# Two joints of a token stage re-ordered, and the head of a sampling stage prepared in another order, in an eight-core DCNv3, attention and MoE kernel

## The chip, the cores and the metric

The kernel runs on 8 NeuronCores of one Trainium2 chip. Each core takes one of the eight images; no core waits for another. The metric is device time in microseconds (us) of the slowest core. TensorE is PE, VectorE is DVE, ScalarE is ACT, GpSimd is POOL and SyncE is SP; each runs its own instruction list in order and waits for others through semaphores. cN is the N-th chunk of a loop.

## The reference

Per image of 56x56x64 in float32: a DCNv3 block (layer norm, depthwise 3x3 convolution, offsets and softmax masks for 16 groups and 9 points, bilinear sampling, output projection, MLP), then an attention in which every token attends over its own 64 features, then a mixture of 8 experts with two chosen for each token. Cut to what matters:

```python
xp = x @ inp_w.T + inp_b
x1 = depthwise3x3(x) + dw_b
off = (x1 @ off_w.T + off_b).reshape(N, H, W, G, P, 2)
m = softmax((x1 @ mask_w.T + mask_b).reshape(N, H, W, G, P), axis=-1)
sampled = grid_sample_bilinear(img(xp), grid(off))
dcn = (sampled * m).sum(points) @ out_w.T + out_b
y = x + dcn                       # dcnv3 ran on layer_norm(x)
x = y + gelu(layer_norm(y) @ fc1_w.T + fc1_b) @ fc2_w.T + fc2_b
t = tokens(x); z = ln(t)
Q, K, V = z @ Wq.T + bq, z @ Wk.T + bk, z @ Wv.T + bv
scores = einsum('bti,btj->btij', Q, K) * scale
t = t + einsum('btij,btj->bti', softmax(scores), V)
z = ln(t)
probs = softmax(z @ gate_w + gate_b); top2 = top_k(probs, 2)
for e in range(8):
    out += weight(top2, e) * (gelu(z @ W1[e] + b1[e]) @ W2[e] + b2[e])
return t + out
```

## The kernel before

Every order below is written out by hand, engine by engine; nothing is re-ordered by a scheduler. An engine that waits holds up all that stands behind it in its list.

**Sampling stage** (`conv_stage`). The tokens are cut into NBLK = 7 blocks of 3 or 4 tiles and G = 16 groups, so 112 "units" (block, group). For each tile of a unit PE multiplies the table `tab` with x weights `hx` (`tile`, L512, 9 points), and DVE multiplies by y weights and reduces (L840). Behind that stand, per unit: SP's spread of x positions (`ab<-px_dram`), ACT's `dx_abs` and `last_third` on x (L621, L629) and `dy_abs`, `dy_hat` on y (L611, L615), DVE's `x_weights` (L794), and POOL's `distances` (y distances for unit u+2, L881), `weights` (y weights times mask for unit u+1, L905) and `collect`. Each block needs its positions, and these need the depthwise convolution `x1` of its tokens. Block 0 gets that from DVE (`first_taps`); all later blocks get it from POOL: 9 taps for each half image row block, `add_tap` (a product, L930, and a sum, L933). POOL makes EARLY_TAPS = 10 taps ahead of the loop, 8 of them (FIRST_TAPS) ahead of the distances of units 0 and 1, and TAPS_PER_GROUP = 2 at the end of each unit. PE's `positions(1, ...)` (L475 to L486) waits for `2 * taps_until(1)` steps, which is 18 taps, and stands in PE's list among the tiles of the unit with g = 4 of block 0; an assert at L330 says that the taps made by then are enough.

The head of this stage: SP loads the image in two parts and then ten constants on one semaphore, `s_const`. DVE makes statistics and normalised rows (`statistics`, `scales`, `normalized`, L684 to L717), PE transposes rows and makes table and positions in `early_order` (L344), ACT copies and pads them. ACT's `mask_exp(0)`, `dy_abs(0)`, `dy_hat(0)` stand at set places of `early_order`.

**Token stage** (`token_stage`). NTB = 7 token tiles b (4 columns of 128 tokens each, the last 1). A pipelined loop over t makes output projection, norm "h", MLP, and norm "n" (`norm_first`, `norm_second` on DVE with POOL's `rstd` between; `n_transposes` on PE; `nt` copies on ACT). `xn` has two slots: norm "h" writes slot 0, "n" slot 1. Then 49 attention units n in groups q of GU = 4: `prepare(q)` and `first_diagonals` on DVE (for q = 0; POOL's `diagonal(q)` for the others) make `qd`; PE `scores(n)`, ACT `exps(n)`, PE `sums`, DVE `collect(n)`, then `attend(q)`, PE `permute(q)`. Last the MoE loop over chunks c = 0 to 6 and experts e = 0 to 7: PE `hidden` for two experts, ACT `hidden_gelu`, DVE `gated` (times the gate rows that came by DMA), PE `expert` into `moe_ps`, ACT `moe_copy`, PE `out_transposes`, DVE `finish`. Beside it, ahead by a chunk or two, runs the routing: `norm_first/second("c", c)`, `c_transposes`, `c_copy`, `gate`, `gate_first`, `gate_exp`, `gate_second`, `gate_transposes`, `gate_copies`, and SP's store and spread of the gates (`gates<-g_dram`, `gt_f<-g_dram`). ACT needs one function table for exp and another for gelu, so each `gate_exp` in the loop stands between two table loads. The constants T_AT, L_AT, O_AT, W_AT (L1138) say at which e a step stands in PE's and ACT's lists.

```python
            for c in range(NTB + 1):          # DVE before
                for e in range(E):
                    if e == 0 and 1 <= c + 2 < NTB:
                        norm_first("c", c + 2)
```

## Time and profile before

| what | us |
|---|---|
| median of three runs (lowest, highest) | 1329.87 (1328.45, 1331.12) |
| the profiled execution's own time | 1331.78 |
| its span, core 5, the slowest | 1330.0 |
| spans of the eight cores | 1316.7 to 1330.0 |
| PE busy in the span | 1202.2 (90%) |
| DVE, ACT, POOL busy | 1135.7, 1041.4, 700.9 |

The span runs from the first to the last instruction of core 5; 1.78 us of the profiled execution lie around it. Times in rows count from the span's start. On core 5 the sampling stage's units fill about 50 to 975, the output projection and MLP the time to about 1044, the attention units to about 1208, the MoE loop the rest.

### The profile page before, as it was taken

Reading aid. Unit: us, or ns where it says so; the run is one execution under the profiler, and the core shown is the slowest. Engines: PE = TensorE matmul, PEld = TensorE weight load, DVE = VectorE, ACT = ScalarE, POOL = GpSimd, SP = SyncE. Lnnn points to the kernel's source line nnn. Section 1 sums busy time; section 2 is a strip of 40 time slices with the busy share of each in tenths; the row PEclk is TensorE's granted clock in tenths of the full one; section 3 lists DMA queues with packets and bytes.
Section 4 is the critical chain, followed back from the end, with each engine's and each line's share of the span. In section 5 each row is a group of like instructions: output and inputs, shape, how many; then the busy total and the mean of one; then the engine's idle time right before and its main releaser. Section 6 shows DMA issues by size and latency. Waiting matters only on the chain. (4 is left out here: it accounts for less than half of the span.)

```text
span 1330.0 us, 26005 instructions; the slowest of 8 cores (1316.7 to 1330.0 us)
## 1 busy us (share of the span) xinstructions
PE 1202.2 (90%) x9169; PEld 987.6 (74%) x9169; DVE 1135.7 (85%) x4090; ACT 1041.4 (78%) x1090; POOL 700.9 (53%) x867
## 2 busy tenths in 40 slices
PE   5798889899999899899999999999988799987997
PEld 2788888888888888898989898999976333323443
DVE  7699999999989998999999998999976587878663
ACT  3798898898897988899898888999933677764554
POOL 1899987777777764544555454555543132321000
PEclk9999999999999999999999999999977699997998
DMA  1888897798999999899989789899910000002444
GB/s 34 195 231 214 221 234 235 209 224 217 220 240 214 224 218 231 211 222 229 232 221 223 186 200 234 232 237 258 243 36 1 0 1 1 1 1 65 133 138 141
DMA packets 67995, 226.31 MB, mean 170 GB/s; under 512 B 24193, under 2 KB 26331, under 8 KB 67859
## 3 DMA queue, kind: packets, MB, share of 16 engines
q1 hardware_dynamic: 67864, 224.64, 67.1%
q8 instruction: 73, 1.20, 0.4%
q14 instruction: 58, 0.48, 0.1%
HBM read 221.09 MB, written 3.53 MB: 169 GB/s over the span
## 5 line engine op out<-in xcount | busy, mean ns | idle before, releaser
L512 PE MATMUL t_ps<-tab,hx 112*124 112x116 f32 (+1 forms) x7200 | 844.8, 277 | 64.6 <-DVE acc L840 48.6
L512 PEld LDWEIGHTS t_ps<-tab,hx 112*124 112x124 f32 (+1 forms) x7200 | 816.0, 191 | 101.6 <-DVE acc L840 80.0
L840 DVE CUSTOM_DVE_ANT_0 t_ps<-t_ps,hy 124x261 f32<-124x261 f32 (+1 forms) x1600 | 637.1, 460 | 61.0 <-PE t_ps L512 60.5
L621 ACT ACTIVATE ab<-ab,hat_bias 112x1488 f32<-112x1488 f32 (+1 forms) x336 | 461.3, 1407 | 50.4 <-DMA ab<-px_dram 49.0
L881 POOL TENSOR_TENSOR dy<-iota_y,py 128x522 f32<-128x522 f32 x224 | 221.2, 988 | 299.3 <-DVE hx L794 299.2
L840 DVE DVE_READ_ACCUMULATOR2_ANT acc<- 124x1 f32 (+1 forms) x1600 | 223.3, 140 | 0.0
L905 POOL TENSOR_TENSOR hy<-dy,mask 128x522 f32<-128x522 f32 x224 | 213.5, 974 | 6.0 <-ACT dy L615 4.1
L794 DVE TENSOR_SCALAR hx<-ab 112x1488 f32<-112x1488 f32 (+1 forms) x224 | 207.7, 927 | 8.5 <-ACT ab L621 8.4
L629 ACT ACTIVATE hx<-ab 112x1488 f32<-112x1488 f32 (+1 forms) x112 | 147.1, 1314 | 13.1 <-PE t_ps L512 13.0
L1432 ACT ACTIVATE e<-s_ps 128x1024 f32<-128x1024 f32 x98 | 95.1, 1023 | 39.0 <-PE s_ps L1196 39.0
L611 ACT ACTIVATE dy<-dy 128x1044 f32<-128x1044 f32 (+1 forms) x112 | 108.7, 970 | 12.4 <-POOL dy L881 12.1
L615 ACT ACTIVATE dy<-dy 128x1044 f32<-128x1044 f32 (+1 forms) x112 | 110.0, 983 | 3.6
L1812 POOL TENSOR_TENSOR qd<-zq,slot 128x512 f32<-128x512 f32 x45 | 45.5, 1042 | 108.5 <-DVE zq L1629 108.5
L1798 POOL TENSOR_TENSOR stat<-stat,half_power 128x4 f32<-128x4 f32 (+1 forms) x21 | 21.0, 1001 | 120.8 <-DVE stat L1581 120.8
L1196 PE MATMUL s_ps<-qd,kst 32*128 32x512 f32 x392 | 76.0, 673 | 6.5 <-POOL qd L1812 4.5
L933 POOL TENSOR_TENSOR x<-x,tap_product 64x224 f32<-64x224 f32 x96 | 67.0, 698 | 7.5
L1432 ACT ACTIVATE he<-fc_c,w_1b 128x512 f32<-128x512 f32 (+1 forms) x56 | 34.2, 640 | 39.9 <-PE fc_c L1196 39.8
L1718 DVE TENSOR_TENSOR he<-he,gates 128x512 f32<-128x512 f32 (+1 forms) x56 | 33.2, 630 | 37.0 <-ACT he L1432 21.3
L1196 PEld LDWEIGHTS s_ps<-qd,kst 32*128 32x128 f32 x392 | 23.3, 193 | 51.7 <-issue 27.7
L930 POOL TENSOR_TENSOR tap_product<-xpad,dw_taps 64x224 f32<-64x224 f32 x96 | 59.2, 617 | 4.0
L1643 DVE TENSOR_TENSOR y<-a_ps,slot 128x512 f32<-128x512 f32 x49 | 33.7, 687 | 29.0 <-PE a_ps L1196 29.0
L1196 PE MATMUL a_ps<-e,vst 128*32 128x512 f32 x392 | 54.3, 626 | 0.3 <-issue 0.3
(163 smaller groups left out, 904.0 us busy)
## 6 DMA issues: line engine op xcount, KB each, us to landing
ab<-px_dram SPq DMA_DIRECT2D x192, 651.0 KB, 7.3
ab<-px_dram SPq DMA_DIRECT2D x144, 504.0 KB, 6.6
gates<-g_dram SPq DMA_DIRECT2D x28, 512.0 KB, 7.3
px_dram<-px_raw SPq DMA_DIRECT2D x4, 279.0 KB
x_in<-in_x_dram SPq DMA_DIRECT2D x6, 128.0 KB, 8.6
s_in<-samp_dram SPq DMA_DIRECT2D x6, 128.0 KB, 9.1
out_dram<-o_sb SPq DMA_DIRECT2D x6, 128.0 KB, 7.6
px_dram<-px_raw SPq DMA_DIRECT2D x3, 216.0 KB
```

Of the source, the lines that this page charges most:

```text
L512: i = nc.tensor.matmul(t_ps[0:m, n % 2, p, 0:YC], hx[:, g % 2, first:first + m], tab[:, g * YC:(g + 1) * YC], start=True, stop=True)
L611: nc.scalar.activation(dy_of(u), dy_of(u), ACT.Abs).then_inc(s_da, 1)
L615: nc.scalar.activation(dy_of(u), dy_of(u), ACT.Relu, scale=-1.0, bias=1.0).then_inc(s_dr, 1)
L621: nc.scalar.activation(v, v, ACT.Abs, bias=hat_bias[:, 0:1]).then_inc(s_ab, 1)
L629: nc.scalar.activation(third(hx, u, 2), third(ab, u, 2), ACT.Relu, scale=-1.0, bias=1.0).then_inc(s_hxa, 1)
L794: V.tensor_scalar(third(hx, u, k), third(ab, u, k), 1.0, 0.0, ALU.subtract, ALU.min).then_inc(s_hx, 1)
L840: i = V.tensor_tensor_reduce(out=tv, in0=tv, in1=hy[0:m, g % 2, l], scale=1.0, scalar=0.0, op0=ALU.mult, op1=ALU.add, accum_out=acc[0:m, g ...
L881: i = Q.tensor_tensor(dy_of(u)[:, at], iota_y[0:LT, :].unsqueeze(1).unsqueeze(1).to_broadcast([LT, n, P, RY]), of_block(py, u)[:, at], ALU ...
L905: i = Q.tensor_tensor(hy[:, u % 2, at], dy_of(u)[:, at], of_block(mask, u)[:, at], ALU.mult)
L933: Q.tensor_tensor(dst, dst, over_tokens(vec[:, 2:3]) if k == 0 else product, ALU.add).then_inc(s_tap, 1)
L1196: return nc.tensor.matmul(dst, lhs, rhs, start=start, stop=stop, **kw)
L1432: return nc.scalar.activation(dst, src, f, **kw)
```

## The change

It has two parts of the sampling stage's head and four of the token stage.

1. `ident` and `vec` are loaded first, on a semaphore of their own (`s_first`); PE's and ACT's first steps wait for that, and for the other eight constants only from the table on.
2. DVE's `statistics(1)` is cut in `squares(1)`, ahead of `first_taps`, and `variance(1)`, behind it. ACT's `sqrt(1)`, `mask_exp`, `dy_abs(0)`, `dy_hat(0)` and DVE's `mask_sum` take other places. POOL: 2 taps, distances of unit 0, 6 taps, distances of unit 1, weights of unit 0; so 8 early taps in place of 10.
3. `xn` gets a third slot, norm "n" alternates between two, and `prepare(0)` and `first_diagonals` move between the two norms of n(6). `first_diagonals` signals after its first unit; PE's `scores(0)` waits for that alone, and for the last tokens' keys from row group 2 on.
4. Norm c1, `gate_second(0)` move into the units; PE and ACT take `gate_transposes(0)`, `hidden(0, 1)`, `c_transposes(1)` and their copies ahead of the loop.
5. In the MoE loop the norm of c+2, its transposes and the gate of c+1 get new places on all engines (T_AT, L_AT, W_AT; `gate_exp` at e 1 in place of 3).

```diff
-        CONSTS = 16 * 10
+        CONSTS, FIRST_CONSTS = 16 * 8, 16 * 2
...
-        TAPS_PER_GROUP, FIRST_TAPS, EARLY_TAPS = 2, 8, 10
+        TAPS_PER_GROUP, FIRST_TAPS, EARLY_TAPS = 2, 2, 8
...
-            for dst, src in ((ident[:], d["c_ident"]),
-                             (hat_bias[:], d["c_hat_bias"]),
+            for dst, src in ((ident[:], d["c_ident"]), (vec[:], d["w_vec"])):
+                sp.dma_start(dst, src).then_inc(s_first, 16)
+            for dst, src in ((hat_bias[:], d["c_hat_bias"]),
...
-            pe.wait_ge(s_const, CONSTS)
-            pe.wait_ge(s_zero, 6)
+            pe.wait_ge(s_first, FIRST_CONSTS)
             for kind, k in early_order:
                 if kind == "rows":
                     rows(k)
                 elif kind == "table":
+                    if k == 0:
+                        pe.wait_ge(s_const, CONSTS)
+                        pe.wait_ge(s_zero, 6)
                     table(k)
...
-            act.wait_ge(s_const, CONSTS)
+            act.wait_ge(s_first, FIRST_CONSTS)
...
-                        sqrt(1)
+                        act.wait_ge(s_const, CONSTS)
...
                     table_rows(k)
+                    if k == 2:
+                        sqrt(1)
...
-                if (kind, k) == ("rows", BPI - 1):
+                if (kind, k) == ("rows", BPI - 2):
                     mask_exp(0)
-                elif (kind, k) == ("table", 3):
+                elif (kind, k) == ("rows", BPI - 1):
                     dy_abs(0)
                     dy_hat(0)
...
-            statistics(1)
+            squares(1)
             dve.wait_ge(s_const, CONSTS)
             dve.wait_ge(s_zero, 6)
             first_taps()
+            variance(1)
             scales(1)
...
             for i in range(FIRST_TAPS):
                 add_tap(i)
-            for u, part in ((0, 0), (0, 1), (1, 0), (1, 1)):
-                distances(u, None, part)
+            for part in range(2):
+                distances(0, None, part)
             for i in range(FIRST_TAPS, EARLY_TAPS):
                 add_tap(i)
+            for part in range(2):
+                distances(1, None, part)
...
-        T_AT, L_AT, O_AT, W_AT = 0, 1, 4, 5
+        T_AT, L_AT, O_AT, W_AT = 7, 0, 4, 4
...
+                if n == 0:
+                    pe.wait_ge(s_tsf, NTB)
+                    pe.wait_ge(s_thf, NTB)
+                    pe.wait_ge(s_qf, 1)
+                elif k == 0 or n == 1:
                     pe.wait_ge(s_qd, q + 1)
-                if n == 0:
-                    pe.wait_ge(s_nt, NTB)
                 for r in range(4):
+                    if n == 0 and r == 2:
+                        pe.wait_ge(s_g1, 2 * NTB)
+                        pe.wait_ge(s_nt, NTB)
...
+            gate_transposes(0)
             sums(NU - 1)
+            hidden(0, 0)
             permute(NG - 2)
-            hidden(0, 0)
-            gate_transposes(0)
             permute(NG - 1)
+            hidden(0, 1)
+            c_transposes(1)
...
+            gate_copies(0)
             A(unread[:], half_power[:, 0:1], ACT.Gelu)
-            gate_copies(0)
+            hidden_gelu(0)
+            c_copy(1)
...
-                    if e == 3 and c + 1 < NTB:
+                    if e == 1 and c + 1 < NTB:
                         gate_exp(c + 1)
...
-                    wait(dve, s_tn, b)
-                    slot_of = 1
+                    wait(dve, s_tn, b - 1)
+                    slot_of = 1 + b % 2
...
                 if t - 4 == NTB - 1:
+                    dve.wait_ge(s_late, LATE_CONSTS)
+                    prepare(0)
                     norm_second("n", NTB - 1)
+                    first_diagonals()
...
                 if n == L_UNIT + 1:
                     gate_first(0)
-                if n == L_UNIT + 2:
                     gate_second(0)
...
+                if n == T_UNIT - 1:
+                    norm_first("c", 1)
+                if n == T_UNIT:
+                    norm_second("c", 1)
             collect(NU - 1)
...
-            norm_first("c", 1)
-            norm_second("c", 1)
             for c in range(NTB + 1):
                 for e in range(E):
-                    if e == 0 and 1 <= c + 2 < NTB:
+                    if e == 1 and c + 2 < NTB:
...
                         norm_first("c", c + 2)
-                    if e == 1 and 1 <= c + 2 < NTB:
+                    if e == 3 and c + 2 < NTB:
                         norm_second("c", c + 2)
-                    if e == 1 and c + 1 < NTB:
+                    if e == 0 and c + 1 < NTB:
                         gate_first(c + 1)
-                    if e == 3 and c + 1 < NTB:
+                    if e == 2 and c + 1 < NTB:
                         gate_second(c + 1)
```

On POOL, the end of the work ahead of the loop before: a tap is L930 and L933, the y distances of units 0 and 1 are the four rows L881, the y weights of unit 0 L905.

```order
L881 TENSOR_TENSOR dy<-iota_y,py 128x522
L881 TENSOR_TENSOR dy<-iota_y,py 128x261
L881 TENSOR_TENSOR dy<-iota_y,py 128x522
L881 TENSOR_TENSOR dy<-iota_y,py 128x261
L930 TENSOR_TENSOR tap_product<-xpad,dw_taps 64x224
L933 TENSOR_TENSOR x1<-x1,tap_product 64x224
L930 TENSOR_TENSOR x1<-xpad,dw_taps 64x224
L933 TENSOR_TENSOR x1<-x1,vec 64x224
L905 TENSOR_TENSOR hy<-dy,mask 128x522
L905 TENSOR_TENSOR hy<-dy,mask 128x261
```

The distances have eight taps ahead of them, and two taps stand between them and the weights. The same engine's rows from its first tap on, in the change (a tap is L947 and L950, distances are L898):

```order
L947 TENSOR_TENSOR x1<-xpad,dw_taps 64x224
L950 TENSOR_TENSOR x1<-x1,vec 64x224
L947 TENSOR_TENSOR tap_product<-xpad,dw_taps 64x224
L950 TENSOR_TENSOR x1<-x1,tap_product 64x224
L898 TENSOR_TENSOR dy<-iota_y,py 128x522
L898 TENSOR_TENSOR dy<-iota_y,py 128x261
L947 TENSOR_TENSOR tap_product<-xpad,dw_taps 64x224
L950 TENSOR_TENSOR x1<-x1,tap_product 64x224
```

The distances of unit 0 moved up behind two taps; five more taps, the distances of unit 1 and the weights of unit 0 follow, and two taps fewer are made ahead of the loop.

On DVE, the joint from the MLP to the attention units: `zq` is the end of `prepare(0)`, `qd` is `first_diagonals`, and norm "n" writes `xn2`, 128x256 for tile 5 and 128x64 for tile 6. Before:

```order
L1629 TENSOR_TENSOR zq<-m_a,m_b 128x256
L1635 TENSOR_TENSOR qd<-zq,slot 128x512 x4
L1599 TENSOR_TENSOR xn2<-xc2,stat2 128x256
L1612 TENSOR_TENSOR u<-ub,tm2 128x64
L1573 TENSOR_REDUCE stat2<-u 128x1
L1575 SCALAR_TENSOR_TENSOR xc2<-stat2,u 128x64
L1577 TENSOR_TENSOR xsq2<-xc2 128x64
L1579 TENSOR_REDUCE stat2<-xsq2 128x1
L1581 TENSOR_SCALAR stat2<-stat2 128x1
L1599 TENSOR_TENSOR xn2<-xc2,stat2 128x64
```

In the change (the six rows from `k_ext` to `zq` are `prepare(0)`):

```order
L1605 SCALAR_TENSOR_TENSOR xc2<-stat2,u 128x64
L1607 TENSOR_TENSOR xsq2<-xc2 128x64
L1609 TENSOR_REDUCE stat2<-xsq2 128x1
L1611 TENSOR_SCALAR stat2<-stat2 128x1
L1650 TENSOR_REDUCE k_ext<-kq 128x4
L1651 TENSOR_REDUCE k_ext<-kq 128x4
L1653 TENSOR_SCALAR k_cut<-k_ext,split 128x8
L1655 TENSOR_TENSOR m_a<-kq,k_cut 128x256
L1656 TENSOR_TENSOR m_b<-kq,k_cut 128x256
L1659 TENSOR_TENSOR zq<-m_a,m_b 128x256
L1629 TENSOR_TENSOR xn2<-xc2,stat2 128x64
L1665 TENSOR_TENSOR qd<-zq,slot 128x512 x4
```

The norm of tile 5 and the first half of that of tile 6 now stand ahead of `prepare(0)`, and the last row of the norm of tile 6 stands between it and `qd`.

On ACT, one turn of the MoE loop, where `he` is `hidden_gelu`, `mo` is `moe_copy` of the chunk before, `ge` is `gate_exp`, `nt_c` is `c_copy`. Before:

```order
L1432 ACTIVATE nt_c<-misc 128x256
L1432 ACTIVATE he<-fc_c,w_1b 128x512 x2
L1432 ACTIVATE mo<-moe_ps 128x512
L1432 ACTIVATE he<-fc_c,w_1b 128x512
L1432 ACT_TABLE_LOAD
L1432 ACTIVATE ge<-gl 128x32
L1432 ACT_TABLE_LOAD
L1432 ACTIVATE he<-fc_c,w_1b 128x512 x2
```

In the change:

```order
L1460 ACTIVATE nt_c<-misc 128x256
L1460 ACTIVATE he<-fc_c,w_1b 128x512 x2
L1460 ACT_TABLE_LOAD
L1460 ACTIVATE ge<-gl 128x32
L1460 ACT_TABLE_LOAD
L1460 ACTIVATE he<-fc_c,w_1b 128x512
L1460 ACTIVATE mo<-moe_ps 128x512
L1460 ACTIVATE he<-fc_c,w_1b 128x512 x2
```

The two table loads and the exp moved from behind the fourth gelu of a chunk to ahead of its third, and so ahead of `moe_copy`.

## Rows read from the trace of the kernel before

Rows of a timeline give start and length in us, engine, line, operation, out<-in, shapes and count; in brackets the idle time of the engine just before and what ended it.

**Rows 1.** The page's slices of the granted clock, and its costliest group.

```profile
PEclk9999999999999999999999999999977699997998
...
L512 PE MATMUL t_ps<-tab,hx 112*124 112x116 f32 (+1 forms) x7200 | 844.8, 277 | 64.6 <-DVE acc L840 48.6
```

**Rows 2.** Timeline of PE, head.

```profile
13.04 0.63 PE L458 MATMUL t_ps<-ident,x_in 112*64 112x112 f32 x2 [13.04 <-DMA x<-in_c_aug_dram]
```

**Rows 3.** Timeline of DVE, head.

```profile
10.69 1.30 DVE L715 TENSOR_TENSOR x_in<-xc,stat 112x128 f32<-112x128 f32 x6
...
56.09 0.44 DVE L840 CUSTOM_DVE_ANT_0 t_ps<-t_ps,hy 128x261 f32<-128x261 f32 x1
```

**Rows 4.** Timeline of POOL, head and block 0.

```profile
33.38 0.66 POOL L930 TENSOR_TENSOR x<-xpad,dw_taps 64x224 f32<-64x224 f32 x1 [26.40 <-ACT xpad L558]
...
45.06 3.40 POOL L881 TENSOR_TENSOR dy<-iota_y,py 128x522 f32<-128x522 f32 x4
...
84.83 1.08 POOL L881 TENSOR_TENSOR dy<-iota_y,py 128x522 f32<-128x522 f32 x1
...
91.72 1.08 POOL L881 TENSOR_TENSOR dy<-iota_y,py 128x522 f32<-128x522 f32 x1
```

**Rows 5.** Timeline of ACT, head.

```profile
46.87 0.86 ACT L611 ACTIVATE dy<-dy 128x783 f32<-128x783 f32 x1 [5.05 <-POOL dy L881]
```

**Rows 6.** Timeline of PE, block 0 and a later stop.

```profile
87.44 1.00 PE L485 MATMUL ring<-x,w_pos 68*72 68x496 f32 x2
...
178.89 9.74 PE L512 MATMUL t_ps<-tab,hx 112*124 112x116 f32 x72 [1.52 <-DVE acc L840]
```

**Rows 7.** Windows of core 5: length, busy PE, PEld, DVE, ACT, POOL, PEclk, DMA, GB/s.

```profile
182.00:184.00 2.00, 2.00 (x12) 2.00 (x12) 2.00 (x9) 2.00 (x2) 1.01 (x2) 0.53 0.98 239
184.00:186.00 2.00, 2.00 (x21) 2.00 (x20) 1.34 (x8) 2.00 (x3) 1.26 (x2) 1.00 0.70 169
```

**Rows 8.** Timeline of DVE, MLP to attention units.

```profile
1030.99 0.42 DVE L1599 TENSOR_TENSOR xn<-xc,stat 128x256 f32<-128x256 f32 x1 [5.69 <-PE tr_n L1201]
...
1035.46 0.42 DVE L1620 TENSOR_REDUCE k_ext<-kq 128x4 f32<-128x256 f32 x1 [1.69 <-ACT kq L1432]
...
1037.82 2.50 DVE L1635 TENSOR_TENSOR qd<-zq,slot 128x512 f32<-128x512 f32 x4
```

**Rows 9.** Timeline of PE, MLP to attention units.

```profile
1040.71 0.69 PE L1196 MATMUL tr_n<-ident,xn 128*64 128x128 f32 x2 [5.12 <-DVE xn L1599]
...
1044.59 2.09 PE L1196 MATMUL s_ps<-qd,kst 32*128 32x512 f32 x8 [0.56 <-ACT nt L1432]
```

**Rows 10.** Timeline of PE, attention units to MoE loop.

```profile
1220.71 1.22 PE L1196 MATMUL misc<-ident,xn 128*128 128x128 f32 x4 [4.59 <-DVE xn L1599]
1222.41 1.03 PE L1196 MATMUL misc<-w_gate,nt_c 128*128 128x16 f32 x4 [0.47 <-ACT nt_c L1432]
1223.37 2.08 PE L1196 MATMUL fc_c<-nt_c,w 64*128 64x256 f32 x8
1225.38 1.96 PE L1196 MATMUL moe_ps<-gt_f,w_2b 8*64 8x512 f32 x2
```

**Rows 11.** Timeline of DVE, attention units to MoE loop.

```profile
1224.48 0.18 DVE L1672 TENSOR_TENSOR gr<-misc,b_gate 128x32 f32<-128x32 f32 x1
...
1227.40 1.29 DVE L1718 TENSOR_TENSOR he<-he,gates 128x512 f32<-128x512 f32 x2
```

**Rows 12.** Timeline of ACT, a turn of the MoE loop.

```profile
1256.92 0.69 ACT L1432 ACTIVATE he<-fc_c,w_1b 128x512 f32<-128x512 f32 x1 [2.67 <-PE fc_c L1196]
1257.91 0.60 ACT L1432 ACTIVATE mo<-moe_ps 128x512 f32<-128x512 f32 x1 [0.30 <-PE moe_ps L1196]
...
1259.11 1.28 ACT L1432 ACT_TABLE_LOAD   x1
...
1261.94 1.27 ACT L1432 ACTIVATE he<-fc_c,w_1b 128x512 f32<-128x512 f32 x2
```

**Rows 13.** Timeline of PE, MoE loop and its last chunk.

```profile
1258.61 1.04 PE L1196 MATMUL moe_ps<-gt_f,w_2b 8*64 8x512 f32 x2 [0.73 <-issue]
...
1319.39 0.40 PE L1196 MATMUL moe_ps<-gt_f,w_2b 8*64 8x128 f32 x2 [2.96 <-DMA gt_f<-g_dram]
```

More of the change, by code:

```diff
@@ L271, in conv_stage @@
         s_const = sem("const_loaded")
+        s_first = sem("ident_and_vectors_loaded")
         s_zero = sem("zeroed")
@@ L685, in statistics, with variance, squares @@
             def statistics(i):
+                squares(i)
+                variance(i)
+            def variance(i):
+                s, (first, last) = i * LNS, PARTS[i]
+                st = stat[:, :, :, first:last]
+                dve.wait_ge(s_ln, s + 4)
+                V.tensor_reduce(st[:, 0], xsq[:, :, first:last], AX.X, ALU.add).then_inc(s_ln, 1)
+                dve.wait_ge(s_ln, s + 5)
+                V.tensor_scalar(st[:, 1], st[:, 0], 1.0 / C, 1e-6, ALU.mult, ALU.add).then_inc(s_ln, 1)
+            def squares(i):
                 s, (first, last) = i * LNS, PARTS[i]
@@ L700, in statistics @@
                 V.tensor_tensor(square, centred, centred, ALU.mult).then_inc(s_ln, 1)
-                dve.wait_ge(s_ln, s + 4)
-                V.tensor_reduce(st[:, 0], square, AX.X, ALU.add).then_inc(s_ln, 1)
-                dve.wait_ge(s_ln, s + 5)
-                V.tensor_scalar(st[:, 1], st[:, 0], 1.0 / C, 1e-6, ALU.mult, ALU.add).then_inc(s_ln, 1)
             def scales(i):
@@ L820, in _ @@
             z_rows(5)
+            mask_sum(0)
             z_rows(6)
-            mask_sum(0)
             mask_scale(0)
@@ L1005, in token_stage @@
         stat = sb("stat2", [TP, 2, 4, NT])
-        xn = sb("xn2", [TP, 2, NT, C])
+        xn = sb("xn2", [TP, 3, NT, C])
         samp_t = sb("samp_t", [TP, 2 * TP])
@@ L1097, in token_stage @@
         s_qd = sem("qd_ready")
+        s_qf = sem("first_unit_qd_ready")
         s_sc = sem("scores_filled")
@@ L1231, in n_transposes @@
                 wait(pe, s_nt, b)
-                transposes(tr_n, xn[:, 1], columns(b)).then_inc(s_tn, 1)
+                transposes(tr_n, xn[:, 1 + b % 2], columns(b)).then_inc(s_tn, 1)
             def fc1(b):
@@ L1415, in _ @@
                     k = c * E + e
-                    if 0 <= c < NTB and e % 2 == 0 and k:
+                    if 0 <= c < NTB and e % 2 == 0 and k > 2:
                         hidden(c, e // 2)
-                    if e == T_AT and c + 1 < NTB:
-                        c_transposes(c + 1)
+                    if e == T_AT and c + 2 < NTB:
+                        c_transposes(c + 2)
                     if e == L_AT and c + 1 < NTB:
@@ L1542, in _ @@
                     gate_exp(0)
+            gate_copies(0)
             A(unread[:], half_power[:, 0:1], ACT.Gelu)
-            gate_copies(0)
+            hidden_gelu(0)
+            c_copy(1)
             for c in range(NTB + 1):
                 for e in range(E):
-                    if 0 <= c < NTB:
+                    if 0 <= c < NTB and c * E + e:
                         hidden_gelu(c * E + e)
-                    if e == T_AT and c + 1 < NTB:
-                        c_copy(c + 1)
+                    if e == T_AT and c + 2 < NTB:
+                        c_copy(c + 2)
                     if e == 2 and c >= 1:
                         moe_copy(c - 1)
-                    if e == 3 and c + 1 < NTB:
+                    if e == 1 and c + 1 < NTB:
                         gate_exp(c + 1)
@@ L1636, in first_diagonals @@
                                         slot[:, 0].unsqueeze(2).to_broadcast([TP, 8, C]), ALU.mult)
+                    if k == 0:
+                        i.then_inc(s_qf, 1)
                 i.then_inc(s_qd, 1)
@@ L1747, in _ @@
                 if t - 4 == NTB - 1:
+                    dve.wait_ge(s_late, LATE_CONSTS)
+                    prepare(0)
                     norm_second("n", NTB - 1)
+                    first_diagonals()
                 if t == 2:
                     zeros_and_ones()
-                if t == NTB + 2:
-                    dve.wait_ge(s_late, LATE_CONSTS)
-                    prepare(0)
-                    first_diagonals()
             for n in range(NU):
@@ L1825, in _ @@
                 rstd(k, columns(b))
-                if (kind, b) == ("c", 0):
+                if (kind, b) == ("c", 1):
                     diagonal(NG - 1)
```

2 lines of the change are left out of this document (1 added, 1 removed).

## The prediction, made before the changed kernel ran

> **What bounds the kernel now.** I read the page first: the two rows to see are the matmul group of the sampling stage, 844.8 us busy of a span of 1330.0, and the slices of the granted clock, which are at or near full until the MLP and low around the token stage's joints [rows 1]. Nothing in the change touches that matmul group or the 112 units behind the first few, so what can move lies in four short stretches: the head, the joint from the MLP to the attention units, the joint from the units to the MoE loop, and the loop itself. For each I then read the timelines of the engines that wait there. A measurement of this kernel tells about 0.2%, 2.66 us, from no change.
>
> **Head.** PE's first transposes start at 13.04, released by the last constant [rows 2], while DVE had begun the normalised rows at 10.69 [rows 3]; one such row takes a sixth of 1.30. With `s_first` PE starts at about 11.1, so 1.9 us earlier. Later POOL is idle 26.40 us until 33.38, then makes eight taps until 45.06, and only then y distances [rows 4]; ACT stands idle 5.05 us for these [rows 5]. With two taps ahead of the distances (11.68 / 8 = 1.46 each), they end at 31.5 + 2.9 + 1.7 = 36.1, before ACT comes to them. So ACT's chain moves up 5.05 + 1.9 = 6.95 us. I take 6.3 for the first reduce (56.09 [rows 3]): the square root of the second part now stands between DVE's `variance(1)` and `scales(1)` with no taps to hide it, for which I charge 0.65, between nothing and the 1.30 of the row work that it holds up.
>
> That is not what the stage keeps. Positions of block 1 wait for 18 taps on POOL. Before, 10 early taps and 2 per unit were enough at the end of the fourth unit, 84.83, and PE came there at 87.44 without a wait [rows 4, 6]. Now 8 + 2 x 5 are needed: the end of the fifth unit, 91.72 before [rows 4], which is 91.72 - 6.3 = 85.4 now, while PE arrives at 87.44 - 6.3 = 81.1. PE waits 4.3 us and goes on 87.44 - 85.4 = **2.0 us** ahead of before. A stop of PE costs more than its length: behind an idle 1.52 us at 178.89 [rows 6] the window 182 to 184 has a granted clock of 0.53 and 12 matmuls, against 21 in the next at 1.00 [rows 7]. That is close to the half level (1.2 in place of 2.4 GHz), and these 2 us alone lose 9 matmuls, 0.9 us. This stop is nearly three times as long, so I take 2.3 for what follows it. PE runs without a pause for the next units, so that is lost. **Head: -2.0 + 2.3 = +0.3**, between -2.0 (the clock stays) and +2.5 (the loss is twice that).
>
> **MLP to attention units.** `n_transposes(6)` and with it `scores(0)` wait for DVE's row of tiles 5 and 6, which stand behind `prepare(0)` and four diagonals: PE is idle 5.12 us at 1040.71 and starts the scores at 1044.59 [rows 9]. The tile-5 row was late because DVE had waited 5.69 us for PE's transposes of an earlier one before it went on, `prepare(0)` itself then waits for ACT's `kq` at 1035.46 and ends at 1037.82, and the diagonals take 2.50 [rows 8]. Now the third slot takes the first of these waits away, norms 5 and 6 are done ahead of 1035.46, and behind `zq` come a 64-element row (a quarter of 0.42, with overhead 0.25) and one diagonal of 2.50 / 4 = 0.63: 1037.82 + 0.25 + 0.63 + 0.1 for the hand-over = 1038.8. Scores start **5.8 us** earlier. Tile 6's keys, asked for at the third row group, come by PE and ACT in about 2 us behind 1038.1, so they may hold the scores for up to 0.8. The bounds are -5.0 and, if the clock comes back earlier too, -7.2: the eight score passes at 1044.59 take 2.09 [rows 9], about double those at full clock.
>
> **Units to MoE loop.** Before, PE is idle 4.59 us for DVE's norm c1 and the first expert's bias matmul starts at 1225.38 [rows 10]. The norm leaves this place, but what takes it is on the path as well: norm c1 and both halves of the gate come ahead of the last collects, and the last permute ends some 0.6 later, at about 1216.7. On PE, `hidden(0, 1)` (2.08), `c_transposes(1)` (1.22), ACT's copy (PE waited 0.47 for it) and `gate(1)` (1.03) now follow it [rows 10]: 1216.7 + 4.8 = 1221.5. DVE's `gate_first(1)` takes 1227.40 - 1224.48 = 2.92 [rows 11] and now stands ahead of the first `gated`. With 1.29 / 2 for one `gated` [rows 11] the first expert can start at 1221.5 + 2.92 + 0.65 + 0.1 = 1225.2, against 1225.38: no gain. PE meanwhile waits some 3.8 us at the half clock, at which the bias matmul takes 1.96 where the same takes 1.04 later [rows 10, 13]; if that holds the clock down for three or four more groups of such length it costs up to 3 us. I take **+1.2**, between -1.0 and +3.0.
>
> **MoE loop.** A chunk has one bubble of 0.73 us, where PE waits for `moe_copy` [rows 13]. ACT's load, exp, load took 1261.94 - 1259.11 = 2.83 behind that copy, and are now ahead of the third gelu, where ACT was idle 2.67 [rows 12]. That cover shrinks: `c_transposes` (1.22 at half clock [rows 10], so about 0.6) no longer stand between the two hidden matmuls, while ACT's copy of them, about 0.28, leaves too. So the third gelu comes 2.83 - (2.67 + 0.28 - 0.6) = 0.48 late, of which the 0.30 that ACT waits for PE at `moe_copy` [rows 12] hides part: 0.18 per chunk, over the five chunks with a routing behind the first **+0.9** (0 to +2.4, the latter without the 0.30 of cover).
>
> The Trainium skill, "ScalarE: Activation LUTs", section "What ACT_TABLE_LOAD costs", speaks against this place: a switch of function set costs its load and a drain, about 2.66 us in all. The rows of this kernel show no drain: two loads with an exp between them take 2.83 us from the first to the next gelu [rows 12]. By the page the pair would be some 5.5, and this term +14.
>
> **End.** The last chunk's first expert waits 2.96 us for the gate rows' DMA on this core [rows 13]; its `gate_transposes` now stand one expert (1.04) earlier. Other cores had no such wait in this execution, so I take **-0.6** (0 to -2.0).
>
> **Sum.** +0.3 - 5.8 + 1.2 + 0.9 - 0.6 = -4.0. Made against the profiled execution, 1331.78 (span 1330.0 and 1.78 around it), that is 1327.8; that execution stands 1.9 above the median of 1329.87, so the median becomes **1325.9**.
>
> **Rivals.** *The head survives.* PE reaches the positions later than I think, or the taps are faster behind the re-ordered start, or the stages behind absorb the stop: then the head gives -6.3 in place of +0.3, in all -10.6: 1319.3. For it: DVE has work queued in those windows, and POOL's pace there, 6.9 us per unit [rows 4], is the slowest of its stage. Against: a PE that runs without a pause behind 87.44 cannot make up 4 us.
>
> *Nothing to measure.* Joint 1 pays its 5.8, but the half clock behind two new stops of PE (tap wait and first gate) costs 2 us more than I took at each: in all +4, which leaves 0: 1329.9. For it: a clock of 0.53 behind a stop of 1.5 us [rows 7] and the low slices of the page [rows 1].
>
> *Slower.* The loads now stand ahead of `moe_copy`, and the exp between them waits for `gate_first`, whose logits need PE's `gate(c + 1)`, moved to the start of the same chunk. If they come later than the end of the first load, every microsecond goes into the bubble of each chunk, five times. It decides from 1.3 us per chunk on (5 x 1.3 = 6.5 against -4.0, and 2.66 is what can be told). The work it would wait behind is a selection like the one of 2.92 [rows 11]: half of that is 7.3 over five chunks, all of it 14.6, so with the sum +3.3 to +10.6; in the middle 1337. For it: by my count the logits come hardly 0.1 us ahead of the exp. Against: DVE has no work ahead of `gate_first` at that place.
>
> *Switches that cost double.* If in their new place the two switches took twice the 2.83 of the old one [rows 12], each chunk would lose 2.83 more: -4.0 + 14.2 = +10, 1340. A drain behind each load, as the page of the Trainium skill named above has it, would be such a mechanism. The rows, in which the exp starts when the load ends, speak against it.
>
> **How the numbers follow.** Forecast 0.50; head survives 0.18; nothing to measure 0.19; slower 0.10; double switches 0.03. The forecast's own range is 1323 to 1329: its bounds by themselves reach from -2.3 (head) and -2.2 (second joint) on one side to +2.2 and +1.8 on the other, and do not all fall one way. Under 1327.2 lie 0.42 of its 0.50, the rest is within 0.2%. Faster: 0.42 + 0.18 + 0.04 of "nothing to measure" = 0.64. Same: 0.08 + 0.15 = 0.23. Slower: 0.10 + 0.03 = 0.13. The range leaves out the slower cases and the lower part of the surviving head: 1319.3 to 1330.5.
>
> **What would show it.** Right: PE idle some 4 us at the first positions of block 1 (released by POOL's `x`), scores(0) at about 1044.6 - 5.8 plus the head's shift, PE idle 3 to 4 us ahead of the first expert, the bubble of a chunk about 0.9. Wrong: no wait at these positions and a first reduce 6 us earlier that keeps its lead at the last unit; a bubble over 1.5 us; scores that wait for ACT's `nt`; a chunk of the loop that is shorter than before.

## The result: slower by 0.9%, lost in the MoE loop

The changed kernel takes 1342.18 us (1340.6 to 1344.04) against 1329.49 for the kernel before; the ratio is 1.0094 (1.0078 to 1.011), some 12.5 us. The forecast was 1325.9 with a range up to 1330.5.

A table by stage shows where it went. Each number is the mean over the eight cores of the profiled execution, worked out from the start of DVE's first and last reduce of the sampling stage, of the first score matmul, of the first expert's bias matmul, and from the core's end.

| us, mean of eight cores | before | changed | difference |
|---|---|---|---|
| first reduce | 55.65 | 50.83 | -4.8 |
| last reduce of the sampling stage | 975.39 | 976.72 | +1.3 |
| last reduce to scores(0) | 64.08 | 60.91 | -3.2 |
| scores(0) to first expert | 180.50 | 180.57 | +0.1 |
| first expert to the end | 101.69 | 113.42 | +11.7 |

The last four differences add up to +9.9 us. That is a mean over the cores of one execution each; the 12.5 us are of the slowest core, over four.

The page of the changed kernel, granted clock in slices and the costliest group (core 0, 1338.0 us, is its slowest; rows of before are of core 5):

```profile
PEclk9979999999999999999999999999987899987877
...
L514 PE MATMUL t_ps<-tab,hx 112*124 112x116 f32 (+1 forms) x7200 | 844.4, 277 | 61.3 <-DVE acc L857 51.1
```

Against [rows 1] the big group is the same work (844.4 us), and the last four slices, the MoE loop, read 7, 8, 7, 7 where they read 7, 9, 9, 8.

**Head.** The timeline of DVE at the first reduce (start, length, engine, line, operation, in brackets the idle time before and what ended it):

```profile
50.16 0.76 DVE L810 TENSOR_SCALAR hx<-ab 112x1152 f32<-112x1152 f32 x1 [5.15 <-POOL hy L922]
50.83 0.43 DVE L857 CUSTOM_DVE_ANT_0 t_ps<-t_ps,hy 128x261 f32<-128x261 f32 x1
```

The timeline of PE at block 1's first positions:

```profile
86.50 1.93 PE L487 MATMUL ring<-x,w_pos 68*72 68x496 f32 x2 [4.30 <-POOL x L950]
```

Windows behind it (length, busy PE, PEld, DVE, ACT, POOL, granted clock, DMA share, GB/s):

```profile
86.50:92.00 5.50, 5.50 (x20) 4.43 (x21) 0.00 (x0) 3.50 (x5) 1.17 (x2) 0.50 0.48 138
...
97.50:103.00 5.50, 5.50 (x42) 4.72 (x41) 4.23 (x18) 2.27 (x4) 2.51 (x4) 0.97 0.46 150
```

The first reduce waits for POOL's y weights and comes 4.8 us earlier on the mean of the cores, 5.3 on core 5 (50.82 against 56.09 [rows 3]). PE then waits 4.30 us for POOL's taps, as predicted, where it did not wait at 87.44 [rows 6]. It goes on only 0.7 us ahead of before (86.48 against 87.13 on the mean). Behind the stop PE does 20 matmuls in 5.5 us at the half level and 42 when the clock is back.

**MLP to attention units.** The timeline of DVE, at `prepare(0)` and the diagonals:

```profile
1035.20 0.42 DVE L1650 TENSOR_REDUCE k_ext<-kq 128x4 f32<-128x256 f32 x1
...
1037.58 2.49 DVE L1665 TENSOR_TENSOR qd<-zq,slot 128x512 f32<-128x512 f32 x4
```

The timeline of PE at the first scores:

```profile
1039.25 0.66 PE L1216 MATMUL tr_n<-ident,xn 128*64 128x128 f32 x2 [1.20 <-ACT nt L1460]
1039.84 2.71 PE L1216 MATMUL s_ps<-qd,kst 32*128 32x512 f32 x8
```

The same transposes before:

```profile
1043.38 0.66 PE L1196 MATMUL tr_n<-ident,xn 128*64 128x128 f32 x2 [1.20 <-ACT nt L1432]
```

`prepare(0)` no longer waits for `kq` ([rows 8] had 1.69 us), the diagonals stand behind the last row of the norm, and the scores start 2.26 us after the first diagonal does; before, scores came 6.77 us after [rows 8, 9]. Both distances are the same on every core. What holds the scores now is neither DVE's row nor the diagonal: they stand in PE's list behind the last tile's transposes, and these wait 1.20 us for ACT's copy `nt` of the tile before (1038.09 to 1039.11), while the first of the four diagonals ends at 1038.26.

**Units to MoE loop.** The timeline of PE, at `gate(1)` and the first expert:

```profile
1215.79 1.03 PE L1216 MATMUL misc<-w_gate,nt_c 128*128 128x16 f32 x4 [0.47 <-ACT nt_c L1460]
1220.53 1.97 PE L1216 MATMUL moe_ps<-gt_f,w_2b 8*64 8x512 f32 x2 [3.70 <-DVE he L1750]
```

The timeline of DVE, at `gate_first(1)` and `gated(0)`:

```profile
1216.86 0.19 DVE L1704 TENSOR_TENSOR gr<-misc,b_gate 128x32 f32<-128x32 f32 x1 [3.62 <-PE misc L1216]
...
1219.79 0.68 DVE L1750 TENSOR_TENSOR he<-he,gates 128x512 f32<-128x512 f32 x1
```

PE waits 3.70 us for `gated(0)`, and DVE has the selection of chunk 1 (2.93 us, 1216.86 to 1219.79) ahead of it. The 4.59 us for the norm [rows 10] went; this wait took its place.

**MoE loop.** The timeline of ACT around one `moe_copy`:

```profile
1269.28 1.26 ACT L1460 ACTIVATE he<-fc_c,w_1b 128x512 f32<-128x512 f32 x2 [1.69 <-PE fc_c L1216]
1270.57 1.28 ACT L1460 ACT_TABLE_LOAD   x1
1271.86 0.23 ACT L1460 ACTIVATE ge<-gl 128x32 f32<-128x32 f32 x1
1272.11 1.28 ACT L1460 ACT_TABLE_LOAD   x1
1273.40 0.69 ACT L1460 ACTIVATE he<-fc_c,w_1b 128x512 f32<-128x512 f32 x1
1273.99 0.59 ACT L1460 ACTIVATE mo<-moe_ps 128x512 f32<-128x512 f32 x1
```

The timeline of PE over four chunks, bias matmuls (`gt_f`) at their starts:

```profile
1238.52 1.04 PE L1216 MATMUL moe_ps<-gt_f,w_2b 8*64 8x512 f32 x2 [1.82 <-issue]
...
1254.22 1.26 PE L1216 MATMUL moe_ps<-gt_f,w_2b 8*64 8x512 f32 x2 [1.82 <-issue]
...
1269.71 1.08 PE L1216 MATMUL moe_ps<-he,w 128*64 128x512 f32 x4
...
1271.79 1.07 PE L1216 MATMUL moe_ps<-he,w 128*64 128x512 f32 x2
1274.68 1.24 PE L1216 MATMUL moe_ps<-gt_f,w_2b 8*64 8x512 f32 x2 [1.82 <-issue]
...
1295.13 1.22 PE L1216 MATMUL moe_ps<-gt_f,w_2b 8*64 8x512 f32 x2 [1.82 <-issue]
```

Windows behind the stop ahead of 1254.22:

```profile
1254.20:1259.40 5.20, 5.18 (x13) 1.73 (x13) 3.62 (x14) 0.50 (x1) 1.39 (x1) 0.57 0.02 9
1259.40:1264.60 5.20, 5.20 (x18) 3.00 (x20) 1.72 (x3) 1.52 (x3) 0.00 (x0) 0.50 0.01 3
1264.60:1269.80 5.20, 5.20 (x28) 2.55 (x28) 1.29 (x2) 2.17 (x4) 0.00 (x0) 0.95 0.95 274
```

Two gelus end at 1270.54; load, exp, load fill the time to 1273.40; the third gelu and then `moe_copy` follow. PE was done with the chunk before at 1271.79 + 1.07 = 1272.86 and stands still 1.82 us, where it was 0.73 [rows 13]. The view names no releaser for this stop (`issue`); that it is `moe_copy` is read from the times: PE goes on 0.10 us after the copy ends (1273.99 + 0.59 = 1274.58), and so it did before (1257.91 + 0.60 = 1258.51 and 1258.61 [rows 12, 13]). The two experts in one row of PE (x4) take 1.08 us together. The windows show the price: behind the stop the clock is at 0.57 and 0.50, and PE does 13 and 18 matmuls in 5.2 us, then 28 at 0.95. The chunk from 1254.22 to 1274.68 takes 20.46 us, as does the next; before, a chunk took 15.62 (1242.99 to 1258.61 on core 5). The chunk from 1238.52 to 1254.22, at full clock, takes 15.70 with the same stop of 1.82 us ahead of it.

**End.** The timeline of PE at the last chunk's first expert:

```profile
1326.59 0.65 PE L1216 MATMUL moe_ps<-gt_f,w_2b 8*64 8x128 f32 x2 [1.63 <-DMA gt_f<-g_dram]
```

The last chunk's first expert still waits for the gate rows' DMA on this core, 1.63 us, less than [rows 13].

### The profile page after: what moved, and what is told of

It is laid out like the page before. It is cut to its first block and busy times, and to the rows that moved or that the text cites. A ratio compares the mean times of both kernels' runs of the same rounds, so it can differ in the third digit from the quotient of the medians.

```text
span 1338.0 us, 26008 instructions; the slowest of 8 cores (1324.8 to 1338.0 us)
## 1 busy us (share of the span) xinstructions
PE 1209.2 (90%) x9169; PEld 991.5 (74%) x9169; DVE 1135.2 (85%) x4090; ACT 1041.1 (78%) x1090; POOL 702.1 (52%) x867
## 5 line engine op out<-in xcount | busy, mean ns | idle before, releaser
L514 PE MATMUL t_ps<-tab,hx 112*124 112x116 f32 (+1 forms) x7200 | 844.4, 277 | 61.3 <-DVE acc L857 51.1
L898 POOL TENSOR_TENSOR dy<-iota_y,py 128x522 f32<-128x522 f32 x224 | 221.8, 991 | 304.1 <-DVE hx L810 303.6
L950 POOL TENSOR_TENSOR x<-x,tap_product 64x224 f32<-64x224 f32 x96 | 67.4, 702 | 7.5
L947 POOL TENSOR_TENSOR tap_product<-xpad,dw_taps 64x224 f32<-64x224 f32 x96 | 60.1, 626 | 3.9
```

The costliest lines, as they stand in the source:

```text
L514: i = nc.tensor.matmul(t_ps[0:m, n % 2, p, 0:YC], hx[:, g % 2, first:first + m], tab[:, g * YC:(g + 1) * YC], start=True, stop=True)
L898: i = Q.tensor_tensor(dy_of(u)[:, at], iota_y[0:LT, :].unsqueeze(1).unsqueeze(1).to_broadcast([LT, n, P, RY]), of_block(py, u)[:, at], ALU ...
L950: Q.tensor_tensor(dst, dst, over_tokens(vec[:, 2:3]) if k == 0 else product, ALU.add).then_inc(s_tap, 1)
```

## The experiments

Two theories stood against each other for the loop. *Loads*: ACT's two table loads ahead of `moe_copy` make the stop, and the stop brings the half clock. *Order*: PE's new order in the loop brings it, whatever ACT does. For the head: the tap wait gives its gain back, or the stop is absorbed. Ratios are to the kernel before on the same chip.

**The exp behind the copy.**

```diff
-                    if e == 1 and c + 1 < NTB:
+                    if e == 2 and c + 1 < NTB:
                         gate_exp(c + 1)
```

> The changed kernel with gate_exp one expert later on ScalarE (e 2 in place of e 1), so that moe_copy of the chunk before stands ahead of the two table loads; nothing else differs. Theory (loads): the two loads and the exp hold up moe_copy, that makes PE's bubble of 1.82 us per chunk, and this bubble brings the half clock in the chunks of 19 to 20.5 us. Then the bubble falls to 0.6 to 0.9, no chunk of 2 to 5 shows the half clock, a chunk takes 14.5 to 15.0 us, and the whole is 12 to 17 us faster than the changed kernel: 1325 to 1330. Rival (order): the half clock comes from PE's new order in the loop (experts in pairs, transposes and gate at other places), not from the wait. Then the bubble gets shorter by about 1 us but half clock and chunks of over 18 us stay: 1335 or more.

Measured: 0.994 (0.9917 to 0.9964), about 1321.5. The timeline of ACT on its slowest core:

```profile
1253.69 0.60 ACT L1460 ACTIVATE mo<-moe_ps 128x512 f32<-128x512 f32 x1 [0.30 <-PE moe_ps L1216]
1254.31 1.28 ACT L1460 ACT_TABLE_LOAD   x1
```

The timeline of PE over the same chunk:

```profile
1250.51 1.08 PE L1216 MATMUL moe_ps<-he,w 128*64 128x512 f32 x4
...
1252.58 1.07 PE L1216 MATMUL moe_ps<-he,w 128*64 128x512 f32 x2
1254.39 1.04 PE L1216 MATMUL moe_ps<-gt_f,w_2b 8*64 8x512 f32 x2 [0.73 <-DVE he L1750]
...
1269.01 1.04 PE L1216 MATMUL moe_ps<-gt_f,w_2b 8*64 8x512 f32 x2 [0.73 <-DVE he L1750]
```

`moe_copy` waits 0.30 us for PE again and the loads come behind it; PE's stop is 0.73, a chunk is 1269.01 - 1254.39 = 14.62 us. The clock is full from chunk 1 to the start of chunk 5. One edit takes back some 20 us, three more than the upper end of what was expected; 17.2 of it are in the loop (96.23 us on the mean from the first expert to the end, against 113.42). PE's new order in the loop is still there, so *Order* falls. That the loads make the stop is shown; that the stop brings the half clock, the run with the filled stop shows below.

**Ten early taps.**

```diff
-        TAPS_PER_GROUP, FIRST_TAPS, EARLY_TAPS = 2, 2, 8
+        TAPS_PER_GROUP, FIRST_TAPS, EARLY_TAPS = 2, 2, 10
```

> The changed kernel with ten early taps on POOL in place of eight (two, distances of unit 0, eight, distances of unit 1, weights of unit 0); nothing else differs. Theory (tap wait): PE's wait of 4.30 us for POOL's x at the first positions of block 1 goes, and with it the half clock behind it; the first reduce comes 2.5 to 3 us later than in the changed kernel (about 53.5), the last unit 4 to 7 us earlier than there (972 to 975 on core 5), in all 1335 to 1338.5. Rival (absorbed): the stop is covered by work queued on DVE and POOL, so the last unit moves by less than 1.5 us and the time stays at 1341 to 1343.

Measured: 1.0054 (1.0033 to 1.0076), about 1336.7. The timeline of PE at block 1's positions:

```profile
79.64 6.45 PE L514 MATMUL t_ps<-tab,hx 112*128 112x116 f32 x54 [0.55 <-DVE acc L857]
85.92 1.00 PE L487 MATMUL ring<-x,w_pos 68*72 68x496 f32 x2
```

The stop is gone, the matmuls run up to the positions. The first reduce is at 53.07 and the last at 973.36 on the mean of the cores, 3.4 us earlier than in the changed kernel (977.9 on core 5, later than expected there). The tap wait is shown. The later first reduce has a price of its own: PE stops for 3.3 to 3.9 us in the first unit (cores 0 and 4), and on every core the clock is at the half level for 3 to 7 us from about 53 to 55 on, as it is on one core only of the changed kernel.

**The stop filled.**

```diff
+                    if e == 3 and 1 <= c < NTB:
+                        for j in range(2):
+                            mm(unused_ps[:], ident[:], w_1[:, 4 * j:4 * j + 4, :].rearrange("p e h -> p (e h)"))
                     if 0 <= k - 3 < NTB * E:
                         expert(k - 3)
```

> The changed kernel with two additional matmuls (512 columns each, about 1 us each at full clock, into a PSUM bank that nobody reads) on PE just ahead of the first expert of chunks 1 to 6, where PE waits for moe_copy; they are added work and change nothing that is computed. Theory (loads, and the clock as the price): with the stop filled the clock stays full in the loop, a chunk takes 15.7 to 16.2 us each instead of up to 20.5, in all 7 to 12 us faster than the changed kernel: 1330 to 1335. Rival (order): the clock falls all the same, since it was not the stop; chunks stay at 18 to 21 us and the time at 1341 to 1346. If the clock had nothing to do with the loss (a wait that only goes along with it), the time is the same or up to 3 us longer.

Measured: 0.9979 (0.9966 to 0.9992), about 1326.7, so 15 us less than the changed kernel by doing more work. The timeline of PE over one chunk:

```profile
1253.69 1.99 PE L1216 MATMUL unused_ps<-w,ident 128*128 128x512 f32 x4
1255.60 1.07 PE L1216 MATMUL moe_ps<-gt_f,w_2b 8*64 8x512 f32 x2
...
1271.36 1.07 PE L1216 MATMUL moe_ps<-gt_f,w_2b 8*64 8x512 f32 x2
```

Two windows of the same chunk:

```profile
1254.00:1259.00 5.00, 5.00 (x19) 1.78 (x18) 4.76 (x17) 2.25 (x5) 1.39 (x1) 1.00 0.17 65
1259.00:1264.00 5.00, 5.00 (x28) 2.56 (x28) 3.12 (x6) 2.71 (x6) 0.00 (x0) 1.00 0.12 33
```

The added matmuls stand where PE stood still, the chunk is 1271.36 - 1255.60 = 15.76 us, and the clock is 1.00. ACT's loads are where the change put them. So the 1.1 us by which the stop grew is the small part, and the half clock behind it the large one: this run keeps the first and loses the second. The gain is above the 7 to 12 expected. On the mean of the cores 12.7 of it are in the loop (100.75 against 113.42): beside the chunks of 20.5 the changed kernel has chunks of 17.3 and 19.0 us, partly at half clock, and on core 0 the last chunk ran at half clock too.

**Both.** The two edits together.

> The changed kernel with both: gate_exp at e 2 and ten early taps. If the two causes are separate, the gains add: 1342 - (12 to 17) - (4 to 6.5), so 1319 to 1326, faster than the kernel before by 4 to 10 us. If either theory falls, what it would have given is missing: 1328 to 1337.

Measured: 0.9922 (0.9901 to 0.9944), about 1319.1. The gains add, as far as the intervals tell: one by one they are 20.7 and 5.5 us, together 23; this version beats the kernel before by 10 us.

**Each part alone, on the kernel before.** The head as in the diff (sampling stage only):

```diff
+            for dst, src in ((ident[:], d["c_ident"]), (vec[:], d["w_vec"])):
+                sp.dma_start(dst, src).then_inc(s_first, 16)
...
+        TAPS_PER_GROUP, FIRST_TAPS, EARLY_TAPS = 2, 2, 8
```

> The kernel before with the sampling stage's part of the change alone (first constants, second variance behind the taps, distances ahead, eight early taps); the token stage is the one before. Theory (tap wait gives the head back): the first reduce comes 5 to 6 us earlier, PE waits 4.3 us for POOL at block 1's positions and runs at half clock behind it, the last unit comes on the mean of the cores at the same time as before or up to 3.5 us later; the time is 0 to 3.5 us longer than before. Rival (the head is a gain and the token stage alone costs): 1 to 5 us shorter than before.

Measured: 1.0014 (1.0004 to 1.0024), 1.9 us longer; PE waits 4.28 to 4.30 us at block 1's positions on every core; the first reduce is at 50.71 (4.9 earlier, just under the 5 to 6 expected), the last at 977.05, 1.7 later than before. The head is no gain.

The first joint alone (this run also has `gate_second(0)` one unit earlier):

```diff
+        xn = sb("xn2", [TP, 3, NT, C])
...
+                    prepare(0)
                     norm_second("n", NTB - 1)
+                    first_diagonals()
```

> The kernel before with the joint from the MLP to the attention units alone (third slot of xn, prepare(0) between the norms of the last tile, scores(0) on the first diagonal). Theory: the stretch from the last unit's reduce to scores(0) is 5 to 6 us shorter on every core and nothing behind it gives this back: the time is 4.5 to 6.5 us shorter than before, 1323 to 1325. Rival (given back): what is won at the joint turns into a wait or a half clock in the attention units, so that the MoE loop starts less than 3 us earlier.

Measured: 0.9966 (0.9955 to 0.9978), 4.5 us shorter. The stretch to scores(0) is 60.43 against 64.08 on the mean of the cores, 3.7 us and not 5 to 6 on every core; from scores to the first expert 0.8 us come back. The loop starts 3.1 us earlier (1216.83 against 1219.97), so the rival, less than 3, falls only just. The gain in time is real and stands at the lower edge of what was expected; for the stretch the theory was too high by a third.

The second joint and the loop alone:

```diff
+        T_AT, L_AT, O_AT, W_AT = 7, 0, 4, 4
...
+                    if e == 1 and c + 1 < NTB:
                         gate_exp(c + 1)
```

> The kernel before with the joint from the units to the MoE loop and the loop's new places alone (gate_exp at e 1 among them). Theory (loads): the bubble of 1.82 us and the half clock in chunks 2 to 5 come from here alone, and the joint itself gives nothing: 13 to 18 us longer than before, 1343 to 1348. Rival (a mix of parts makes the loss, by where the chunks fall in time): less than 9 us longer.

Measured: 1.0125 (1.011 to 1.014), 16.6 us longer, with the same 1.82 us stops; the loop takes 117.82 us on the mean, longer even than in the whole change; the way from scores to first expert is 180.56 against 180.50. The three parts, +1.9 - 4.5 + 16.6 = +14.0, make the 12.5 of the whole within their intervals.

**A pair parted.** In the run with the exp behind the copy, PE's gate goes back between experts 5 and 6:

```diff
-        T_AT, L_AT, O_AT, W_AT = 7, 0, 4, 4
+        T_AT, L_AT, O_AT, W_AT = 7, 1, 4, 4
```

> The changed kernel with gate_exp at e 2 (as in the run with the exp behind the copy) and with PE's gate(c + 1) back at e 1, between experts 5 and 6 of the chunk before; so two consecutive expert matmuls, which write different halves of moe_ps, are parted again. Theory (pairs): two experts in a row take as long as one (1.08 for both against 1.07 each), so the chunk, 14.62 us in the run with the exp behind the copy, gets 0.9 to 1.1 longer, 15.5 to 15.7, as before the change; 5 to 7 us longer in all than that run. Rival (the shorter chunk came from shorter waits on ScalarE or VectorE): the chunk stays at 14.6 to 14.9.

Measured: 0.9981 (0.9971 to 0.9992), 5.5 us longer than with the pair. The timeline of PE over one chunk:

```profile
1251.17 1.07 PE L1216 MATMUL moe_ps<-he,w 128*64 128x512 f32 x2
1252.18 0.62 PE L1216 MATMUL misc<-w_gate,nt_c 128*128 128x16 f32 x4
1252.72 1.07 PE L1216 MATMUL moe_ps<-he,w 128*64 128x512 f32 x2
...
1256.60 1.04 PE L1216 MATMUL moe_ps<-gt_f,w_2b 8*64 8x512 f32 x2 [0.73 <-DVE he L1750]
...
1272.21 1.04 PE L1216 MATMUL moe_ps<-gt_f,w_2b 8*64 8x512 f32 x2 [0.73 <-DVE he L1750]
```

Parted by the gate, the two experts take 1.07 each where both took 1.08 (x4) in the row at 1250.51 above; the chunk is 1272.21 - 1256.60 = 15.61, as before the change, and the loop 101.23 us on the mean, against 96.23 with the pair. A microsecond per chunk hangs on two experts standing next to each other. The Trainium skill, "TensorE: Matmul & The Clock Gate", section "Part 3: Packing small matmuls — row/col tiling", has matmuls at different tile positions of the array run at the same time; these rows agree, 1.08 us for both.

**One pair more.** On the version with both edits:

```diff
-        T_AT, L_AT, O_AT, W_AT = 7, 0, 4, 4
+        T_AT, L_AT, O_AT, W_AT = 6, 0, 4, 4
```

> The version with gate_exp at e 2 and ten early taps, and with PE's and ScalarE's c_transposes and c_copy one expert earlier (T_AT 6 in place of 7), so that experts 3 and 4 also follow each other. Theory (pairs): one more pair saves about 1 us of PE per chunk: chunks 13.5 to 13.9 in place of 14.62, 4 to 6 us less in all than that version (0.9922 of before), so 1313 to 1316. Rival (another bound): ScalarE's moe_copy or VectorE's selection ends last by now, the chunk stays at 14.3 or more, and the time within 2 us of that version.

Measured: 0.9888 (0.9872 to 0.9903), about 1314.6. The timeline of PE at the first experts of chunks 0 to 2, core 5:

```profile
1215.31 1.96 PE L1216 MATMUL moe_ps<-gt_f,w_2b 8*64 8x512 f32 x2 [3.72 <-DVE he L1750]
...
1231.20 1.04 PE L1216 MATMUL moe_ps<-gt_f,w_2b 8*64 8x512 f32 x2 [0.73 <-DVE he L1750]
...
1244.83 1.04 PE L1216 MATMUL moe_ps<-gt_f,w_2b 8*64 8x512 f32 x2 [0.73 <-DVE he L1750]
```

The chunk is 1244.83 - 1231.20 = 13.63 us, with the 0.73 stop still there. The chunk got shorter by what PE's work did, so PE bounds the loop here.

**gated(0) ahead of the selection.** On that:

```diff
+                    if e == 0 and c == 0:
+                        gated(0)
                     if e == 0 and c + 1 < NTB:
                         gate_first(c + 1)
...
-                    if 0 <= c < NTB:
+                    if 0 <= c < NTB and c * E + e:
                         gated(c * E + e)
```

> The same as the run with three pairs, and on VectorE the first expert's gated(0) ahead of gate_first(1) in chunk 0. Theory (the second joint gained nothing because VectorE's selection of chunk 1, 2.92 us, stands ahead of gated(0)): PE's stop ahead of the first expert falls from 3.7 to under 1 us and the loop starts 2.5 to 3.7 us earlier against the scores; 2 to 4 us less in all than the run with three pairs. Rival: the gates' DMA or the half clock ends last there, and the loop starts less than 1.5 us earlier.

Measured: 0.9878 (0.9861 to 0.9896), about 1313.3, not told apart from the run before (2 to 4 us less were expected). The timeline of PE on core 5:

```profile
1214.27 1.96 PE L1216 MATMUL moe_ps<-gt_f,w_2b 8*64 8x512 f32 x2
...
1220.93 0.63 PE L1216 MATMUL misc<-ident,g_w 128*32 128x128 f32 x2 [0.78 <-DVE g_w L1740]
...
1223.42 2.04 PE L1216 MATMUL fc_c<-nt_c,w 64*128 64x256 f32 x8
```

The stop of 3.72 us is gone, and the loop starts 3.8 us earlier against the scores (176.35 against 180.19 on the mean), so VectorE's order was what held the second joint. But PE then waits 0.78 for the gate weights and still runs at the half level at 1223.42 (2.04 for what takes 1.13), and the loop takes 1.6 us longer (94.16 against 92.55). What the joint gives, the chunk behind it takes back in part.

## Why the prediction was wrong, by its steps

- **Head (+0.3, between -2.0 and +2.5).** The mechanism of the loss was right: 18 taps need a fifth unit, PE stops 4.30 us (4.3 forecast), the gain of the head is given back and a half clock follows. The gain was mis-sized. The sum went by ACT's chain and took 6.3 us; the first reduce now waits 5.15 us for POOL, which makes six taps and the distances of unit 1 ahead of the y weights, and it comes 5.3 us earlier on core 5, 4.8 on the mean. So PE goes on 0.7 us ahead of before and not 2.0. What follows the stop costs 2.0 (0.7 ahead becomes 1.3 late at the last reduce), close to the 2.3 forecast; the clock stays down for 11 us on core 0, 5 to 13 on the others. The head costs 1.3 to 1.9 us.
- **First joint (-5.8, between -5.0 and -7.2).** The direction was right, the path was not. The sum let the scores start 0.1 us after the first diagonal; they start 1.6 us after it (1039.84 against 1038.26), since the last tile's transposes wait for ACT's `nt`. "Scores that wait for ACT's `nt`" was among the prediction's own signs of being wrong. The scores come 4.5 us sooner after the first diagonal, but that diagonal, now behind the norm, comes 1.3 us later after the last reduce (58.65 against 57.31 on the mean), which leaves the 3.2; alone, the joint gave 3.7 in this stretch and 4.5 in time. The term was also taken from core 5, where the stretch had been longest, 66.65 us, and shrank by 5.3 to 61.30; on core 7 it stayed as it was (61.31 and 61.37).
- **Second joint (+1.2, between -1.0 and +3.0).** Right in its new wait (3.70 us for `gated(0)` behind the selection). It measured +0.1: the 1.2 charged for the clock did not come, as the clock was at the half level here before as well (the bias matmul took 1.96 [rows 10], now 1.97). The gain that this wait costs is shown by the last run.
- **MoE loop (+0.9, up to +2.4).** This step failed; measured +11.7 with the end. The place was named (loads ahead of `moe_copy`, longer stop), but the term charged the stop by its length alone and put the half clock behind it at nothing, where the same prediction had charged it in the head and at the second joint. The runs take the 11.7 apart, by the mean time from the first expert to the end: 101.69 before; 96.23 in the new order with the loads behind the copy, -5.5; 100.75 with the loads ahead and the stop filled, +4.5; 113.42 in the change, where the stop is empty and the clock falls, +12.7. The stop's size was wrong too, 1.82 us and not 0.9 (a bubble over 1.5 was a sign of being wrong). I counted as lost cover only the transposes, 0.6; but the gate left its place between experts 5 and 6 too, these became neighbours, and two neighbours take 1.08 us, not 2. So PE reached the wait a microsecond earlier while ACT's 2.83 us stayed. At full clock these two nearly cancel: 15.70 us per chunk against 15.62. That this 0.08 lies near the 0.18 of the sum is luck, as the sum had neither of them.
- **End (-0.6, between 0 and -2.0).** The wait for the gate rows fell from 2.96 on core 5, 2.43 on core 1 and 0.94 on core 7 to 1.63 on core 0 and none elsewhere. The prediction's "other cores had no such wait" misread cores 1 and 7.
- **The rivals.** *The head survives* fell with the stop of 4.30 us and with the head alone, 1.9 us longer. *Nothing to measure* had the half clock as its mechanism, but behind two single stops and not in the loop. *Slower* had the right place and the right direction, but not the mechanism: the logits come in time. DVE has written `gl` at 1270.46, 1.40 us ahead of the exp at 1271.86, where the prediction counted hardly 0.1. *Switches that cost double* fell: load, exp, load take 1273.40 - 1270.57 = 2.83 us as before. That the loads were costly here came from what waits behind them. The rule of the Trainium skill, "ScalarE: Activation LUTs", section "What ACT_TABLE_LOAD costs", that a switch of set costs its load and a drain, does not show here either, as the loads of 1.28 us and the exp of 0.23 fill the 2.83.
- **What stays open.** The same 1.82 us stop brings the half clock in some chunks and not in others. In the changed kernel the one ahead of chunk 1 (1238.52 on core 0, with a bias matmul at full speed) brought none on any core; those ahead of chunks 2, 3 and 4 brought it on all eight, for 3 to 10 us, and these chunks take 15.86 to 20.46 us. With the second joint and the loop alone, five cores lost the clock at chunk 1 already. No run settles which. In the twelve traces no chunk from 1 to 5 that begins with a stop of 0.93 us or less shows the half clock. Nor does a run have the loads ahead of the copy with the pair parted: whether the stop, then about 0.8 us (1.82 less the 1.0 of the pair, an estimate), would have kept the clock is not shown. The Trainium skill, "TensorE: Matmul & The Clock Gate", section "HAM oscillation — how this bites in real kernels", tells of a loop in which PE's wait for a DMA in every turn, longer than the stop here, makes the next turn start at the low clock; the changed loop agrees in part of its turns (18 matmuls in 5.2 us at 0.50), with the shorter stop of 1.82 us.

## What to carry to other kernels

Price a stop of PE by the clock behind it, at every place where a stop grows, and not only where it is new; the filled stop shows that useless matmuls can be cheaper than none. When steps are moved out from between two others, ask what these two do once they are neighbours: here PE got faster by 1 us per chunk, and by the count above that took most of the cover of a pair of table loads away. Put a table switch behind the copy that another engine waits for, not ahead of it.

## What the runs showed of the hardware that was not expected

- Two expert matmuls in a row that write different halves of the partitions of `moe_ps` (64 columns of weights each) take 1.08 us together, and 1.07 us each when another matmul stands between them.
- A stop of PE that grew from 0.73 to 1.82 us put the granted clock of the changed kernel at the half level behind three of four such stops, for 3 to 10 us, and a chunk went from 15.70 to up to 20.46 us; with the stop filled by 2 us of matmuls the clock stays full and the chunk is 15.76.
